# Four stacked graph attention layers: one merged stream of steps for all batches, with a table for every step's place

## The chip, the cores and the metric

The kernel runs on one core of a Trainium2 chip. Five engines work beside each other, each through its own list of instructions in order: TensorE (PE, matrix products; its weight loads are listed as PEld), VectorE (DVE), ScalarE (ACT), GpSimd (POOL) and SyncE (SP, which here only starts transfers). They meet through semaphores. The metric is the device time of one execution in microseconds (us), the median of several.

## What is computed

`x` has 16 batches of 512 nodes with 128 features; `adj` is a 512 by 512 matrix of small integers for each batch. Four layers follow one another, each on the layer norm of `x` with its negative part cut off, and each adds its result to `x`:

```python
h = relu(layernorm(x));  x = x + L0(h, adj)   # 4 weighted score matrices, chosen by adj == 1..4
h = relu(layernorm(x));  x = x + L1(h, adj)   # pairwise: leaky_relu(x_i + x_j) . Wa, 4 heads
h = relu(layernorm(x));  x = x + L2(h, adj)   # 8 heads, leaky_relu(s1_i + s2_j + b)
h = relu(layernorm(x));  x = x + elu(L3(h, adj))  # 1 head

# L1, the heavy one (x: batch, head, node, 32)
s = leaky_relu(x[:, :, :, None, :] + x[:, :, None, :, :], 0.2)
e = einsum('bhijk,hk->bhij', s, Wa); e = where(adj > 0, e, -inf)
out = einsum('bhij,bhjd->bhid', softmax(e), x)
```

Each of the other layers is likewise a masked softmax over 512 by 512 scores, times values. All of it is in float32, with masks and some broadcast rows in bfloat16. Here only the value 1 occurs in `adj` beside 0, but the kernel computes all four kinds.

## The kernel before, in words

A batch passes through three stages. **Early** is layer 0 and what layer 1 needs: `front` (layer norm, its transpose, products with the four vectors), four tiles of 128 rows (for each: four score matmuls into a bank, one copied by ACT and three chosen in by DVE with `copy_predicated`, then relu on ACT, maximum on DVE, exp on ACT, transpose on PE, copy on ACT, product with the values on PE, add on DVE), and the second norm with the projections `y4`, `y_bias`, `y_lift`, `y_row`, `parts_1`. All of early uses one PSUM bank, `early_bank`, so each use waits until the one before has been copied out. **Middle** is the pairwise layer 1: for 16 groups of 32 rows and 8 rounds each, a relu of `y4 + y_bias` is written for four heads to a ring in SBUF (`relu_s`, L681 on ACT and L912/L916 on DVE), and PE adds it over features with `slot_w` (`adds`); then per group `take` (ACT copy), `mirror` (DVE transpose of the symmetric part), `row_mask`, `row_exp`, `row_turn`, `row_copy`, and per four groups `attends` and `join`. The list `HEADS` says for each of the 104 rounds of the first 13 groups which heads DVE computes; the others are ACT's. **Late** is layers 2 and 3: 36 items (32 of layer 2, 4 of layer 3), each a score in one of two banks `z_bank`, relu (ACT L735), maximum (DVE L816), exp (ACT L744), reciprocal and accumulation (DVE L998, L1010), then transposes, products with values and adds, and `final`.

The order of the work is written out ahead. Each engine's work is a set of Python generators (chains), each of which yields a place, a number in a nominal period of 170, before each step; `merged` always goes on with the chain whose next place is lowest, and so lays one fixed list of instructions for each engine. The places come from formulas: constants such as `TILE0`, `RELU0`, `TO_TAKE` and `ITEM`, and for the relus the function `places()`. Each period is merged by itself: `period(b)` lays late and the end of the middle of batch b-1 (`in_part(..., tail)`), early of batch b+1 and the middle of batch b. Nothing of one period can stand ahead of anything of the period before. There are 18 such periods, from b = -1, which holds only early of batch 0, to b = 16, which holds only late of batch 15. The first and the last batch use the same places as all others.

Among banks: `turn_bank` and `value_bank` are shared by middle and late, and `use_before` finds from the places which use stands ahead of each, to wait for it. `sums_bank` (two), `mask_bank` and `z_bank` (two) belong to one purpose each. SP loads `adj` and `x` of batch b+1 in period b: `adj` when the last score of the batch before is made, `x` (into the one buffer `x_in`) when its last tile has been added.

Of the kernel before, what the change touches and what calls it, by code (L numbers as in the profile page):

```python
# [13 lines left out]
P = 128  # L14
BATCH, NODES, DIM = 16, 512, 128
TILES = NODES // P
KINDS = 4
# [24 lines left out]

PERIOD = 170.0
# [7 lines left out]
LAG = 2.97  # L51
LAG_BLOCK = 1.84
LAST = 164
HEAVY_FIRST = 23.93
HEAVY_LAST = 126
RATE = 0.55
SHARE_BEFORE = 0.499
SHARE_HEAVY = 0.547
SHARE_AFTER = 0.601
# [4 lines left out]


def places():

    cost = [2 * (170 + 0.69 * width(q)) if q < BLOCKS else max(3.1 * width(q), 200) for q in range(GROUPS)]
    total, done, out = ROUNDS * sum(cost), 0.0, []
    a, z = HEAVY_FIRST, HEAVY_LAST  # L70
    whole = a + (z - a) * RATE + (LAST - z)
    for q in range(GROUPS):
        for m in range(ROUNDS):
            at = whole * done / total
            if at > a:
                at = a + (at - a) / RATE
            if at > z:
                at = z + (at - z) * RATE
            out.append(max(at, out[-1] + (0.65 if q < BLOCKS else 0.5) if out else 0.0))
            done += cost[q]  # L80
    return out
# [26 lines left out]
RELUS, ADDS = [], []  # L108
for r, at in enumerate(places()):
    before, batches = ring_before(r)  # L110
    if RELUS:
        at = max(at, RELUS[-1] + 0.05)
        if not batches:
            at = max(at, ADDS[before // PAIR * PAIR + PAIR - 1] + 0.3)
    RELUS.append(at)
    ADDS.append(max(at + (LAG if r < ROUNDS * BLOCKS else LAG_BLOCK), ADDS[-1] + 0.05 if ADDS else 0.0))


HEADS, owed = [], 0.0
for r in range(ROUNDS * BLOCKS):  # L120
    HEADS.append([])
    for h in range(H1):
        owed += (SHARE_BEFORE if RELUS[r] < HEAVY_FIRST else SHARE_HEAVY if RELUS[r] < HEAVY_LAST else SHARE_AFTER)
        if owed >= 1.0:
            owed -= 1.0
            HEADS[-1].append(h)


TO_TAKE = 2.03
TO_MIRROR = 2.07  # L130
TO_MASKED = 3.15
ROW_STEP = 1.89
TO_EXP = 1.97
TO_TURN = 1.49
TO_COPY = 1.05
TO_ATTEND = 1.45
TO_JOIN = 2.67
TAKE = [ADDS[ROUNDS * q + ROUNDS - 1] + TO_TAKE for q in range(GROUPS)]
MIRROR = [at + TO_MIRROR for at in TAKE]
MASKED = []  # L140
for q in range(GROUPS):
    MASKED.append(max(TAKE[q] + TO_MASKED, MASKED[-1] + ROW_STEP if q else 0.0))
MASK = [max(MASKED[q] - 2.2, MASKED[q - 1] + 0.9 if q else 0.0) for q in range(GROUPS)]
EXPS = [at + TO_EXP for at in MASKED]
TURNS = [at + TO_TURN for at in EXPS]
COPIES = [at + TO_COPY for at in TURNS]
ATTEND = [COPIES[PER_TILE * t + PER_TILE - 1] + TO_ATTEND for t in range(TILES)]
JOIN = [at + TO_JOIN for at in ATTEND]


NORM0 = 0.273
TURN0 = NORM0 + 9.0
FIRST0 = 17.64
STEP0 = 25.4
SCORE = 3.27
RELU0 = 13.83
MAX0 = 16.7
EXP0 = 17.33
PT0 = 19.94
PTC0 = 20.29  # L160
ATT0 = 22.09
ADD0 = 24.2
TILE0 = [FIRST0 + STEP0 * t for t in range(TILES)]
MASKS0 = [4.0 + 1.5 * n for n in range(KINDS)]
MASK1 = 4.83
NORM1 = TILE0[-1] + ADD0 + 2.0
TURN1 = NORM1 + 9.0
STEP1 = 2.93
Y4 = [TURN1 + STEP1 * (h + 1) + 0.5 for h in range(H1)]
YBIAS = Y4[-1] + STEP1  # L170
LIFT = YBIAS + STEP1
VEC1 = LIFT + STEP1
YROW = VEC1 + STEP1
PARTS1 = YROW + STEP1 + 0.5

def clear(at, held, span):
    moved = True
    while moved:  # L180
        moved = False
        for first, last in held:
            for shift in (-PERIOD, 0.0, PERIOD):
                if at < last + shift + 0.1 and at + span > first + shift - 0.1:
                    at, moved = last + shift + 0.2, True
    return at


TURN_HELD = list(zip(TURNS, COPIES))
VALUE_HELD = list(zip(ATTEND, JOIN))  # L190
NORM2 = 17.01
STEP2 = 2.51
TURN2 = clear(NORM2 + 8.5, TURN_HELD, 2.0)
VEC2 = clear(TURN2 + 3.5, VALUE_HELD, 1.3)
PROJ2 = clear(VEC2 + 3.0, VALUE_HELD, 1.5)
PARTS2 = clear(PROJ2 + 4.0, VALUE_HELD, 1.5)
ITEM = [PARTS2 + 3.0 + STEP2 * n for n in range(ITEMS2)]
RELU2 = 1.33
MAX2 = 3.33
EXP2 = 4.41  # L200
RECIP2 = 6.17
SUM2 = RECIP2 + 0.3
TO_PT = 1.45
PT = [clear(ITEM[H2 * t + H2 - 1] + SUM2 + TO_PT, TURN_HELD, 1.5) for t in range(TILES)]
ATT = [clear(at + 3.0, VALUE_HELD, 2.0) for at in PT]
NORM3 = ATT[-1] + 2.5
TURN3 = clear(NORM3 + 6.5, TURN_HELD, 1.3)
VEC3 = clear(TURN3 + 2.5, VALUE_HELD, 1.3)
PROJ3 = clear(VEC3 + 2.5, VALUE_HELD, 1.5)
PARTS3 = clear(PROJ3 + 3.0, VALUE_HELD, 1.3)  # L210
STEP3 = 1.51
ITEM += [PARTS3 + 2.5 + STEP3 * t for t in range(TILES)]
RELU3 = 1.27
MAX3 = 2.96
EXP3 = 5.02
for t in range(TILES):
    PT.append(clear(max(ITEM[ITEMS2 + t] + 4.8, PT[-1] + 1.6, ATT[-1] + 0.1), TURN_HELD, 1.2))
    ATT.append(clear(PT[-1] + 2.4, VALUE_HELD, 1.4))
PTC = [at + (1.5 if n < TILES else 1.2) for n, at in enumerate(PT)]
ADD = [at + (2.0 if n < TILES else 1.4) for n, at in enumerate(ATT)]  # L220
FINAL = ADD[-1] + 0.5


class Uses:
# [8 lines left out]
    def upto(self, batch, name):  # L233
# [3 lines left out]
EARLY_USES = Uses(["turn0"] + [f"{what}{t}" for t in range(TILES)  # L237
                               for what in [*(f"score{k}." for k in range(KINDS)), "pt", "attn"]]
# [8 lines left out]

TURN_PLACES = {**{("middle", f"row{q}"): TURNS[q] for q in range(GROUPS)},
               **{("late", what): PERIOD + at for what, at in
                  [("turn2", TURN2), *((f"pt2.{t}", PT[t]) for t in range(TILES)),  # L250
                   ("turn3", TURN3), *((f"pt3.{t}", PT[TILES + t]) for t in range(TILES))]}}
VALUE_PLACES = {**{("middle", f"attend{t}"): ATTEND[t] for t in range(TILES)},
                **{("late", what): PERIOD + at for what, at in
                   [("vec2", VEC2), ("proj2", PROJ2), ("parts2", PARTS2),
                    *((f"attn2.{t}", ATT[t]) for t in range(TILES)),
                    ("vec3", VEC3), ("proj3", PROJ3), ("parts3", PARTS3),
                    *((f"attn3.{t}", ATT[TILES + t]) for t in range(TILES))]}}


def use_before(table, stage, name, batch):  # L260

    mine = table[stage, name]
    order = sorted((at + PERIOD * later - mine, which, later) for which, at in table.items()
                   for later in (-2, -1, 0, 1, 2))
    for at, which, later in reversed(order):
        if at >= 0:
            continue
        if 0 <= batch + later < BATCH:
            return which, later
    return None, 0  # L270
# [7 lines left out]
def merged(chains):  # L278

    waiting = []  # L280
    for n, chain in enumerate(chains):
        at = next(chain, None)
        if at is not None:
            waiting.append((at, n, chain))
    while waiting:
        at, n, chain = min(waiting)
        waiting.remove((at, n, chain))
        at = next(chain, None)
        if at is not None:
            waiting.append((at, n, chain))  # L290


def in_part(table, tail):

    return [(n, at - PERIOD * tail) for n, at in enumerate(table) if (at >= PERIOD) == tail]

# [25 lines left out]
def build(nc, x, adj, a_k, w1, wa, w2, a_w, a_b, w3, a1, a2, out):  # L322
    with ExitStack() as ctx:
# [74 lines left out]
        relu0 = pe_t[:, :, :].rearrange("p t i -> p (t i)")  # L398
# [27 lines left out]
        early_ready = sem("early_ready"); early_free = sem("early_free")  # L426
        turn_ready = sem("turn_ready"); turn_free = sem("turn_free")
# [23 lines left out]
        def bank_free(engine, table, free, stage, name, k):  # L451
            which, later = use_before(table, stage, name, k)
            if which is not None:
                semaphore, uses = free[which[0]]
                engine.wait_ge(semaphore, uses.upto(k + later, which[1]))

        def periods(period):

            for b in range(-1, BATCH + 1):
                period(b, b % 2)  # L460

        def has(b, later):
            return 0 <= b + later < BATCH

        @block.sync
        def _(sp):
            def load_adj(k):
                since(sp, masks0_ready, k * KINDS)
                since(sp, mask1_ready, k)
                since(sp, early_ready, EARLY_USES.upto(k - 1, f"score{KINDS - 1}.{TILES - 1}"))  # L470
                sp.dma_start(adj_i, adj[bass.ds(k, 1), :, :].rearrange(
                    "o (t p) j -> p (o t) j", p=P)).then_inc(adj_in, 16)
# [836 lines left out]
```

## Time and profile before

| | |
|---|---|
| median of 3 runs | 3289.83 us (3278.37 to 3298.12) |
| profiled execution | 3276.35 us, its span 3274.4 us |
| PE busy | 2738.0 us, 84% of the span |
| DVE busy | 2818.5 us, 86% |
| ACT busy | 2768.1 us, 85% |
| POOL busy | 151.8 us, 5% |
| transfers | 12 GB/s on the mean |

A stage is read from windows of the span. The copies of `y_bias` by ACT (L656), one for each batch, mark the start of that batch's middle: the first at 130.5 us, the next at 255.5, and the last, batch 15's, at 2960.1. Between the second and the last lie 14 periods. Idle time of an engine is listed with its releaser, the instruction for which it waited. Where a group of rows is called by a tile, buffer letters and numbers are left out, so all PSUM banks are called `bank`.

### The profile page before, as it was taken

The numbers are of one execution on the slowest core, as the hardware profiler recorded it, in microseconds if no ns is written. First come the engines' busy times: TensorE is split into PE (matmuls) and PEld (weight loads), VectorE is DVE, ScalarE is ACT, GpSimd is POOL, SyncE is SP. The second block draws the span as 40 slices with busy tenths as digits, with TensorE's granted clock in tenths as the row PEclk, the third lists the DMA queues.
The fourth block names the chain that finished last, engine by engine and source line by source line (L and its number), as shares of the span: only waits on it lengthen the run. The fifth ranks groups of instructions, "written<-read, shape, count | busy, mean of one in ns | idle before, by whom it ended". The sixth has DMA issues, their size and how long they took to land. (4 is left out here: it accounts for less than half of the span.)

```text
span 3274.4 us, 87843 instructions
## 1 busy us (share of the span) xinstructions
PE 2738.0 (84%) x33229; PEld 1309.2 (40%) x33229; DVE 2818.5 (86%) x8979; ACT 2768.1 (85%) x6050; POOL 151.8 (5%) x339
## 2 busy tenths in 40 slices
PE   4688888888888888888888888888898888888776
PEld 1234353433435343343434435353343534334242
DVE  2479989999898898989898898988989898997976
ACT  0488979889898998989899798988989899898966
POOL 1000000000000000000000000000000000000000
PEclk9999999999999999999999999999999999999987
DMA  0000000000000000000000000000000000000000
GB/s 19 17 24 2 17 12 1 18 11 18 12 14 15 1 18 11 18 12 10 19 2 18 12 17 12 1 18 11 18 12 14 15 1 18 11 2 12 1 12 4
DMA packets 30480, 39.39 MB, mean 12 GB/s; under 512 B 3048, under 2 KB 19824, under 8 KB 30064
## 3 DMA queue, kind: packets, MB, share of 16 engines
q1 hardware_dynamic: 30064, 33.78, 3.1%
q8 instruction: 269, 4.41, 0.5%
q14 instruction: 147, 1.20, 0.1%
HBM read 21.19 MB, written 4.19 MB: 8 GB/s over the span
## 5 line engine op out<-in xcount | busy, mean ns | idle before, releaser
L1061 PE MATMUL bank<-relu_s,slot_w 128*32 128x512 f32 (+3 forms) x16384 | 1195.1, 413 | 64.8 <-ACT relu_s L681 45.3
L681 ACT ACTIVATE relu_s<-y4b,y_biasb 128x512 f32<-128x512 f32 (+12 forms) x1472 | 749.1, 571 | 0.0
L681 ACT ACTIVATE relu_s<-y4a,y_biasa 128x512 f32<-128x512 f32 (+12 forms) x1472 | 746.0, 569 | 0.0
L1061 PEld LDWEIGHTS bank<-relu_s,slot_w 128*32 128x32 f32 x16384 | 408.9, 111 | 666.6 <-issue 361.8
L912 DVE TENSOR_SCALAR relu_s<-y4a,y_biasa 128x352 f32<-128x352 f32 (+12 forms) x1856 | 586.8, 376 | 15.7 <-ACT y_biasa L656 15.6
L912 DVE TENSOR_SCALAR relu_s<-y4b,y_biasb 128x352 f32<-128x352 f32 (+12 forms) x1856 | 588.6, 375 | 0.0
L816 DVE CUSTOM_DVE_ANT_0 ul<-ul,bank 128x512 f32<-128x512 f32 x576 | 392.7, 682 | 72.4 <-ACT ul L735 67.7
L744 ACT ACTIVATE ul<-ul,nmaxl 128x512 f32<-128x512 f32 x512 | 374.8, 732 | 16.0 <-DVE nmaxl L816 15.6
L735 ACT ACTIVATE ul<-bank 128x512 f32<-128x512 f32 x576 | 344.0, 597 | 31.0 <-PE bank L1061 30.8
L1061 PE MATMUL bank<-h_te,h_ak 128*128 128x512 f32 x512 | 295.3, 660 | 70.6 <-DVE score L867 35.7
L1010 DVE SCALAR_TENSOR_TENSOR acc<-ul,rinvl,acc 128x512 f32<-128x512 f32 x448 | 335.6, 749 | 11.9 <-DVE rinvl L998 0.2
L1061 PE MATMUL bank<-parts_l,pick 128*128 128x512 bf16 x576 | 226.6, 393 | 67.3 <-DVE nmaxl L816 66.0
L709 ACT COPY p_t<-bank 128x512 f32<-128x512 f32 x256 | 149.6, 584 | 108.5 <-PE bank L1087 108.3
L1061 PE MATMUL bank<-pick_c,parts_l 128*128 128x512 bf16 x576 | 225.3, 391 | 0.0
L939 DVE CUSTOM_DVE_ANT_0 e<-e,bank 128x512 f32<-128x512 f32 x256 | 175.0, 684 | 36.3 <-PE bank L1061 29.5
L700 ACT ACTIVATE e<-e,nmax 128x512 f32<-128x512 f32 x256 | 185.5, 725 | 21.4 <-DVE nmax L939 21.4
L1087 PE MATMUL bank<-ident,e 128*128 128x128 f32 x1024 | 170.5, 291 | 37.6 <-ACT e L700 23.1
L867 DVE COPY_PREDICATED score<-is_kind,bank 128x512 f32<-128x512 uint8 x192 | 139.6, 727 | 61.3 <-PE bank L1061 51.2
L1087 PEld LDWEIGHTS bank<-ident,e 128*128 128x128 f32 x1024 | 118.1, 146 | 153.5 <-ACT e L700 83.5
L1061 PE MATMUL bank<-hw,pl_t 128*128 128x129 f32 (+1 forms) x1024 | 161.2, 305 | 6.5 <-ACT pl_t L755 4.5
L1061 PEld LDWEIGHTS bank<-h_te,h_ak 128*128 128x128 f32 x512 | 84.4, 196 | 190.2 <-DVE score L867 76.2
L1061 PEld LDWEIGHTS bank<-hw,pl_t 128*128 128x128 f32 x1024 | 137.2, 208 | 48.1 <-issue 26.9
(193 smaller groups left out, 3263.2 us busy)
## 6 DMA issues: line engine op xcount, KB each, us to landing
h_ak<-in_adj SPq DMA_DIRECT2D x16, 1024.0 KB, 5.4
x_in<-in_x SPq DMA_DIRECT2D x16, 256.0 KB, 2.8
mask_l<-mask_1a SPq DMA_DIRECT2D x8, 512.0 KB, 3.1
out<-x_out SPq DMA_DIRECT2D x16, 256.0 KB, 2.3
mask_l<-mask_1b SPq DMA_DIRECT2D x8, 512.0 KB, 3.1
wa_quad<-in_L_gnn_Wa SPq DMA_DIRECT2D x16, 0.1 KB
w_sb<-in_L_gnn_W SPq DMA_DIRECT2D x3, 64.0 KB
ak_row<-in_L_gnn_a SPq DMA_DIRECT2D x4, 0.5 KB
```

Source lines behind the costliest of these rows:

```text
L681: s.activation(relu_at(r, h), y4[odd][:, h, GROUP * q:NODES], ACT.Relu, bias=y_bias[odd][:, h, r:r + 1]).then_inc(relu_act, 1)
L700: s.activation(e1[:, q, :], e1[:, q, :], ACT.Exp, scale=-1.0, bias=nmax1[:, q:q + 1]).then_inc(exp_ready, 1)
L709: s.copy(p1_t[:, q % PER_TILE, :, :].rearrange("p t i -> p (t i)"), turn_bank[:, :]).then_inc(row_copied, 1)
L735: s.activation(ul[:, n % USLOTS, :], z_bank[n % 2][:, :], ACT.Relu, scale=lift(SLOPE2 if layer == 2 else SLOPE3)).then_inc(relul_ready, 1)
L744: ins = s.activation(u, u, ACT.Exp, scale=-1.0, bias=nmaxl[:, n:n + 1], accum_out=rsuml[:, n:n + 1])
L816: return v_.tensor_tensor_reduce(to, lifted, u, -slope, BIG, ALU.add, ALU.min, nmax)
L867: v_.copy_predicated(score0[:, t % 2, :], is_kind[:, n - 1, t, :], early_bank[:, :]).then_inc(early_free, 1)
L912: v_.tensor_scalar(relu_at(r, h), y4[odd][:, h, GROUP * q:NODES], y_bias[odd][:, h, r:r + 1], 0.0, ALU.add, ALU.max).then_inc(relu_dve, 1)
L939: v_.tensor_tensor_reduce(e1[:, q, :], e1[:, q, :], mask_bank[:, :], -1.0, BIG, ALU.add, ALU.min, nmax1[:, q:q + 1]).then_inc(masked, 1)
L1010: v_.scalar_tensor_tensor(to, u, rinvl[:, n:n + 1], to, ALU.mult, ALU.add).then_inc(acc_ready, 1)
L1061: return T.matmul(o, l, r, start=start, stop=stop, skip_group_check=True)
L1087: ins = T.transpose(to[:, tile(t)], src[:, tile(t)], ident[:, :])
```

## The change

- `periods` and `period` go. `all_batches` gives `merged` the chains of all 16 batches at once, early of batch k starting at 170k, middle at 170(k+1), late at 170(k+2). Steps of neighbouring batches can now stand between each other in any order; a chain may have places below 0 or above 170.
- The formulas of places go. A table `PLACES` gives for each engine and chain the place of each step as a number (1147 of them). Early of batch 0 has rows of its own there (`... first`), and so has late of batch 15 (`... last`).
- `HEADS` is derived from a tuple `DVE_HEADS`: DVE takes the last 1, 2 or 3 heads of each round.
- Layer 0 of batch 0 uses four banks, `z_bank` and `sums_bank`, one for each tile, with semaphores `first_ready` and `first_free` of their own, and its scores and turned weights lie in rows of `e1` in place of `score0` and `pe_t`. Early is split in `front`, `layer0.0` to `layer0.3` and `back`, so the tiles can be interleaved. `early_use` says which bank and count a use has.
- Where a wait was for the last tile, `load_adj`, `load_x`, `masks` and `back` now wait for all four (`early_made`, `early_taken`).
- `use_before` is replaced by `in_front`, which finds the use ahead from the table.

```diff
-            def periods(period):
-                for b in range(-1, BATCH + 1):
-                    period(b, b % 2)
+def all_batches(places, early, middle, late):
+    chains = []
+    for k in range(BATCH):
+        for start, stage, own in ((k, early, " first" if k == 0 else ""), (k + 1, middle, ""),
+                                  (k + 2, late, " last" if k == BATCH - 1 else "")):
+            for name, chain in stage(k, k % 2):
+                chains.append((PERIOD * start, name, places[name + own], chain))
+    return chains

-SHARE_BEFORE = 0.499
-SHARE_HEAVY = 0.547
-SHARE_AFTER = 0.601
+DVE_HEADS = (1, 2, 2, 2, 2, 2, 2, 1, 2, 2, 2, 2, 2, 2, 2, 1, 2, 2, 2, 3, 2, 3, 2, 2, 3, 2, 2, 2, 2, 2, 2, 1, 2,
+             2, 2, 2, 2, 3, 2, 2, 2, 2, 2, 2, 2, 3, 2, 2, 2, 2, 2, 2, 2, 2, 2, 2, 2, 2, 2, 1, 2, 2, 2, 2, 2, 2,
+             2, 2, 2, 2, 2, 2, 2, 2, 2, 2, 2, 3, 2, 3, 2, 3, 2, 3, 2, 3, 2, 3, 2, 3, 2, 3, 2, 3, 2, 3, 2, 2, 3,
+             2, 3, 2, 3, 2)
+HEADS = [range(H1 - n, H1) for n in DVE_HEADS]

+PLACES = {
+    "pe": {
+        "layer0.0 first": (97.299, 97.452, 98.313, 100.094, 103.787, 122.837),
+        "layer0.1 first": (97.309, 97.462, 98.323, 100.104, 111.637, 131.824),
+        "layer0.2 first": (97.319, 97.472, 98.333, 103.521, 130.952, 168.998),
+        "layer0.3 first": (97.329, 97.488, 102.369, 103.531, 134.538, 169.008),
+        "back first": (169.018, 169.019, 169.02, 169.021, 169.022, 169.023, 169.024, 169.025, 169.026, 169.027),
...
+    "act": {
+        "relus": (-6.977, -5.338, 2.674, 6.104, 6.105, 8.28, 13.879, 13.88, 13.881, 13.882, 14.497, 18.551, 18.552,
...
+    "dve": {
+        "masks": (-3.709, 3.825, 10.561, 11.709, 11.71),
+        "front": (-10.142, 1.027, 13.431, 13.432, 13.433, 21.856, 21.857),
...

+        FIRST_BANKS = [*z_bank, *sums_bank]
+        def early_use(k, name):
+            left = len(TILE_USES) * TILES
+            for t in range(TILES):
+                for n, what in enumerate(TILE_USES):
+                    if k == 0 and name == f"{what}{t}":
+                        return FIRST_BANKS[t], first_ready[t], first_free[t], n
+            count = EARLY_USES.before(k, name)
+            return early_bank, early_ready, early_free, count - left if k or name != "turn0" else count
+        def early_taken(engine, k, name):
+            if k >= 0:
+                bank, ready, free, count = early_use(k, name)
+                engine.wait_ge(free, count + 1)
+        def scores0(k, t):
+            return e1[:, 2 * t, :] if k == 0 else score0[:, t % 2, :]

             def load_x(k):
-                since(sp, early_free, EARLY_USES.upto(k - 1, "attn3"))
+                for t in range(TILES):
+                    early_taken(sp, k - 1, f"attn{t}")
```

## Rows read from the trace of the kernel before

**Rows 1.** The page's first part: each engine's busy time, share and instructions.
```profile
PE 2738.0 (84%) x33229; PEld 1309.2 (40%) x33229; DVE 2818.5 (86%) x8979; ACT 2768.1 (85%) x6050; POOL 151.8 (5%) x339
```
**Rows 2.** L656 (the `y_bias` copies): count, ns, first and last start us.
```profile
L656 ACT COPY y_biasa<-bank x8: 585/585/586, 130.5 to 2768.5; 128x512 f32<-128x512 f32 x8
L656 ACT COPY y_biasb<-bank x8: 585/585/586, 255.5 to 2960.1; 128x512 f32<-128x512 f32 x8
```
**Rows 3.** Busy time by windows: from:to, length, each engine busy; granted clock, DMA share, GB/s.
```profile
36.00:61.00 25.00, 15.76 (x26) 5.32 (x24) 4.60 (x10) 3.10 (x5) 0.00 (x0) 1.00 0.00 0
118.00:131.00 13.00, 9.77 (x40) 2.76 (x38) 0.00 (x0) 2.81 (x5) 0.00 (x0) 1.00 0.00 0
131.00:256.00 125.00, 108.84 (x1220) 43.95 (x1224) 100.83 (x307) 106.12 (x219) 4.68 (x7) 0.95 0.05 16
643.00:2573.00 1930.00, 1666.49 (x20558) 801.41 (x20551) 1744.68 (x5543) 1715.09 (x3751) 84.96 (x185) 0.96 0.04 13
1614.00:1630.00 16.00, 13.84 (x406) 10.89 (x406) 12.72 (x42) 8.09 (x16) 0.00 (x0) 1.00 0.01 3
2960.00:3175.00 215.00, 171.01 (x2660) 87.34 (x2656) 178.81 (x590) 184.05 (x412) 6.14 (x17) 0.95 0.03 9
3000.00:3120.00 120.00, 91.96 (x957) 34.44 (x950) 104.24 (x315) 116.59 (x253) 2.39 (x6) 0.95 0.01 2
3175.00:3274.40 99.40, 60.51 (x228) 28.49 (x228) 58.51 (x179) 54.40 (x119) 4.42 (x12) 0.67 0.01 3
3188.00:3238.00 50.00, 34.01 (x107) 9.70 (x104) 45.99 (x131) 42.58 (x99) 0.00 (x0) 0.70 0.00 1
```
**Rows 4.** Timeline, the first batch's first tile: start, length, instruction, idle before it.
```profile
35.35 2.08 PE L1061 MATMUL bank<-h_te,h_ak 128*128 128x512 f32 x2 [3.16 <-DVE h_ak L857]
37.22 0.63 PE L1061 MATMUL bank<-mask_one,far_b 128*128 128x512 bf16 x1
...
47.24 0.72 DVE L867 COPY_PREDICATED score<-is_kind,bank 128x512 f32<-128x512 uint8 x1 [2.44 <-PE bank L1061]
...
50.33 1.12 PE L1087 MATMUL bank<-ident,score 128*128 128x128 f32 x4 [3.34 <-ACT score L642]
...
52.12 2.09 PE L1061 MATMUL bank<-h_row,pe_t 128*128 128x129 f32 x8 [0.68 <-ACT pe_t L646]
```
**Rows 5.** Timeline, the end of the first batch's layer 0 and its first relu.
```profile
111.73 0.87 DVE L826 BATCH_NORM_STATS2 statse<-x_aa 128x6 f32<-128x128 f32 x4
...
131.15 0.49 DVE L912 TENSOR_SCALAR relu_s<-y4a,y_biasa 128x512 f32<-128x512 f32 x1 [15.58 <-ACT y_biasa L656]
```
**Rows 6.** L1061's score and value products: ns min/median/max, first and last start.
```profile
L1061 PE MATMUL bank<-h_te,h_ak x512: 592/592/1222, 35.4 to 2912.0; 128*128 128x512 f32 x171
L1061 PE MATMUL bank<-h_row,pe_t x512: 272/275/583, 52.1 to 2925.9; 128*128 128x129 f32 x171
```
**Rows 7.** The relus of the ring by shape: busy us, mean ns, idle before.
```profile
L681 ACT ACTIVATE relu_s<-y4a,y_biasa 128x512 f32<-128x512 f32 x136 | 87.8, 713 | 0.0
L681 ACT ACTIVATE relu_s<-y4a,y_biasa 128x256 f32<-128x256 f32 x104 | 44.7, 497 | 0.0
L912 DVE TENSOR_SCALAR relu_s<-y4b,y_biasb 128x512 f32<-128x512 f32 x120 | 51.2, 479 | 0.0
L912 DVE TENSOR_SCALAR relu_s<-y4b,y_biasb 128x256 f32<-128x256 f32 x152 | 44.1, 344 | 0.0
```
**Rows 8.** Who waited for whom, 643 to 2573 us: total us, times, longest.
```profile
DVE rinv L875 <- PE bank L1061: 32.6, 10, 3.3
DVE ul L816 <- ACT ul L735: 32.6, 44, 2.2
...
ACT p_t L709 <- PE bank L1087: 72.4, 55, 3.1
ACT pl_t L755 <- PE bank L1087: 26.2, 30, 1.5
...
PE bank L1061 <- DVE nmaxl L816: 50.6, 60, 2.7
```
**Rows 9.** The chain that ended last, one step of VectorE's queue.
```profile
3245.38 0.02 DVEq L836
```

More of the change, by code:

```diff
@@ L167 @@
[L167 to L186, printed above, removed]
@@ L189 @@
[L189 to L204, printed above, removed]
@@ L260, in use_before, with in_front @@
[L260 to L270, printed above, removed]
+def in_front(uses):
+    order = [use for at, use in sorted(uses)]
+    return dict(zip(order[1:], order))
@@ new lines, in uses @@
+def uses(name, steps):
+    own = PLACES["pe"]
+    return [(PERIOD * (k + 1 + (stage == "late")) + at, (stage, steps[n], k))
+            for k in range(BATCH) for stage in ["late" if name.startswith("late") else "middle"]
+            for n, at in enumerate(own.get(f"{name} last", own[name]) if k == BATCH - 1 else own[name]) if n in steps]
+LATE_LAYERS = [(layer, t) for layer in (2, 3) for t in range(TILES)]
+TURN_FRONT = in_front(uses("row_turn", {q: f"row{q}" for q in range(GROUPS)})
+                      + uses("late_fronts", {0: "turn2", 4: "turn3"})
+                      + uses("late_attends", {2 * n: f"pt{layer}.{t}" for n, (layer, t) in enumerate(LATE_LAYERS)}))
@@ L280, in merged @@
     waiting = []
[L281 to L284, printed above, removed]
+    for n, (start, name, places, chain) in enumerate(chains):
+        if next(chain, "over") is None:
+            waiting.append((start + places[0], n, 0))
     while waiting:
[L286 to L295, printed above, removed]
+        first = min(waiting)
+        waiting.remove(first)
+        _, n, step = first
+        start, name, places, chain = chains[n]
+        if next(chain, "over") is None:
+            waiting.append((start + places[step + 1], n, step + 1))
+def all_batches(places, early, middle, late):
[6 more added lines that the diff above has]
+    return chains
 STARS = [(q, m) for q in range(BLOCKS) for m in range(ROUNDS)]
@@ L1126, in early, with back, use @@
+            def back(k, odd):
+                def use(name):
+                    bank, ready, free, count = early_use(k, name)
+                    since(pe, free, count)
+                    return bank, ready
+                yield
                 pe.wait_ge(xn_ready[0], 2 * k + 2)
[L1127 to L1128 removed]
+                bank, ready = use("turn1")
+                turn(bank, rows(x_norm[0][:, :, :])).then_inc(ready, 1)
```

753 lines of the change are left out of this document (381 added, 372 removed), and 33 rows, old and new, of the table PLACES.

## The prediction

> **What bounds the kernel now.** I read the page's busy shares first: three engines at 84 to 86% and transfers idle [rows 1], so no engine is full and none can be left out. The `y_bias` copies cut the span [rows 2]: 130.5 us until batch 0 can start its pairwise layer, 125.0 us for the period after it, then (2960.1 - 255.5) / 14 = 193.2 us for each full period, and 314.3 us from 2960.1 to the end. Then the windows [rows 3]. In ten full periods DVE is busy 174.5 us of each 193, ACT 171.5, PE 166.6: idle 18.5, 21.5 and 26.4. The list of waits [rows 8] shows what this idle time is: ACT waits for transposes (72.4 us over ten periods before `row_copy`, 26.2 before the late copies), DVE for attention sums (32.6) and for a relu of ACT (32.6), PE for maxima of DVE (50.6). The longest single wait is 3.3 us. These are waits of lists in fixed order, each engine in turn standing before a step whose input is not there while other work lies behind it. So full periods are bound by the order, with DVE's and ACT's sums as the floor.
>
> The ends are bound by latency. From 35.35 to 111.73 us the first batch's layer 0 goes through one bank: 76.4 us for four tiles [rows 4, 5], in a stretch where PE is busy 15.8 of 25 us and ACT and DVE nearly idle [rows 3]. From 111.73 to 131.15 the second norm and the projections follow. At the end the last batch's late stage stands alone from 3175: 99.4 us, its 32 items paced by DVE, 46.0 of 50 us busy [rows 3].
>
> **The change, part by part.**
>
> *Four banks for batch 0.* The table's order on PE is: score 0 of all four tiles, score 1 of all four, then scores 2 and 3, then transposes and value products. No score waits for a copy of the one before it, since three other tiles lie between. At the durations of this stretch, a first score with its mask takes 37.22 + 0.63 - 35.35 = 2.5 us, another some 2.05, a transpose 1.12, a value product 2.09 [rows 4]. PE is then the bound: 4 x 2.5 + 12 x 2.05 = 34.6, then 4 x 1.12 + 4 x 2.09 = 12.8 with the softmax steps of the last tile (47.24 to 50.33, 3.1 us) hidden beneath the earlier tiles' products, and 0.6 for the last add: 48.0 in place of 76.4, so -28.4 us. But these durations are the slow ones: a score matmul takes 592 ns in the median and up to 1222, a value product 275 and up to 583 [rows 6]. The granted-clock column reads 1.00 here and does not tell it; the durations do: this is the lower level, 1.2 GHz, with PE busy 63% in small pieces. With the four tiles PE works without a gap. If it rises to 2.4 GHz after the four first scores: 10 + 12 x 1.18 (twice 592 ns) = 24.2, the last tile's softmax 3.1, now only partly covered, four halved value products and a transpose 5.6, add 0.6: 33.5, so -42.9. I take -40, nearer the second, since the stretch has 34 us of unbroken matmuls; ends -28 and -45.
>
> The Trainium skill bears on this place (TensorE: Matmul & The Clock Gate, "Part 1: The HAM clock gate"): the array runs at half clock by default and after idleness, and at full clock once it has been kept busy. By that rule this term is the -43; without a rise it is the -28. The trace agrees so far as its slow matmuls (1222 against 592 ns) stand in a stretch with gaps.
>
> *Batch 0's back and first period.* The chain from 111.73 to 131.15 keeps its steps. DVE is idle in 118 to 131 [rows 3]; the table lets it do batch 1's first norm and one mask there, which is 3.7 us of work moved out of a period in which DVE has 24 us free: worth 0 to 3.7, I take -1. POOL meets batch 1's `norms` before batch 0's `split`; its input is there by then, as `x` is loaded during the projections. The SP queue keeps its order.
>
> *The heads.* Before, DVE has 232 of a batch's 416 relus, now 221 (both counted from the lists). Thirteen go to ACT at a total width of 4128 and two come back at 352: net 11 instructions of 3776 columns. ACT costs 281 ns and 0.844 ns a column, from 713 ns at 512 and 497 at 256; DVE 209 ns and 0.527 [rows 7]. So ACT gains 11 x 0.281 + 3776 x 0.000844 = 6.3 us of work in each batch and DVE loses 4.3. ACT then has 171.5 + 6.3 = 177.8 us in a full period and DVE 170.2: ACT is the longer engine, and the floor of a period rises from 174.5 to 177.8.
>
> *The order in a full period.* This is the large term and the uncertain one. No row shows what a new order costs, so it is bounded: below by ACT without idle time, 177.8 (-15.4 a period), above by ACT keeping its 21.5 us idle, 199.3 (+6.1). One hole can be followed. Around the change of batches (1614 to 1630) ACT is busy 8.1 of 16 us while PE is busy 13.8 [rows 3]: the last four groups of a batch go serially through take, mask, exp, transpose and copy, and relus of the next batch may not stand ahead of them. The table puts ACT's relus of the next batch's first two rounds at -7.0 and -5.3: five instructions, 3.6 us, into that hole. Their buffers of the ring are free (their last use is rounds 96 and 100 of 128), and their inputs are made before. It also moves `row_copy` up to 9 places behind its transpose where it was 1, which works on the 72.4 us of waits, and groups items and relus in runs of two to four. For the rest, I read the steps as small shifts of the old ones, all in one direction that the waits ask for. I take ACT's idle time as 9.9: half of the hole's 7.9, and about half of the other 13.6 less one. The period is then 187.7, -5.5, and for 14 periods -77. Ends for the likely case: 184.0 to 191.5, -129 to -24.
>
> *Batch 15's middle* (2960 to 3175, no early work in it): ACT is full from 3000 to 3120, 116.6 of 120 [rows 3], so its 6.3 us are paid there, and the holes at the two borders give some back: 0, between -6 and +6.
>
> *Batch 15's late stage* keeps its instructions and is paced by DVE; its table changes when the value products come. -1, between -4 and +3.
>
> *More waits.* DVE now waits for four tiles where it waited for one, twice a batch: six more waits at 0.02 us, the queue step's length [rows 9], or up to 0.1: +2 to +10 in all where DVE is behind; I take +2.
>
> Sum: -40 - 1 - 77 + 0 - 1 + 2 = -117, and 3276.35 - 117 = 3159 for an execution like the profiled one. That one lay 13.5 us under the median of the runs; I put the same on top: 3172.
>
> **The rivals.** (a) *The order pays fully*: period at or below 184, ACT idle 6 us. For it: the longest waits are over 3 us and few instructions are needed to fill them; against: ACT, DVE and PE fill 10 us stretches in turns, so idle time of one is often work of the other. At 183.5: -136 in place of -77, 3113. (b) *Only the ends pay*: the new order trades one wait for another and the period stays at 193. For it: ACT's added 6.3 us eat what the holes give, and at this fill each shift uncovers the next. 3172 + 77 = 3249. (c) *ACT becomes the bound and it gets slower.* Mechanism: the 11 heads moved to ACT lengthen stretches where ACT is already full (3000 to 3120 is such a one), the adds on PE then wait for ACT's relus, DVE waits behind for its sums. Price: 6.3 us a period while the idle time stays. It decides from ACT idle time above 18 us: then the period is over 193.2 + 40/14 = 196.1 and the 40 us of the first batch are eaten. With all 21.5 kept: +6.1 x 14 = 85, less 40, 3335. Against it: the border hole is open to ACT, and DVE, for which ACT waits at second hand, is 4.3 us lighter. (d) *The four banks don't raise the clock*: +12 on any case, inside the ranges.
>
> **How the numbers follow.** My forecast 58%, with its own range 3115 to 3228. Rival (a) 20%, (b) 14%, (c) 8%. The range 3095 to 3252 holds the forecast, (b), and (a) but for its lowest part; (c) lies outside. Half a per cent of 3290 is 16 us, about what a measurement of this kernel can tell from no change: the forecast, (a) and nearly all of (b) are faster by more than this, 90%; (c) is split between no change 4% and slower 6%.
>
> **What would show it.** The first `y_bias` copy at some 90 us rather than 130.5, the score matmuls there falling from 1.0 us to 0.59 after the first few; a distance of the `y_bias` copies of 187 to 188 over 14 periods; ACT busy 178 and DVE 170 in each, with ACT's waits for transposes well under 7 us; the 16 us around the border with ACT busy over 11; the last 99 us as they were. It would be wrong if the period stays above 191, or if the waits of DVE for ACT's relus grow by what ACT saves.

## The result and the profile after

The changed kernel takes 3058.28 us (median of 4 runs, 3054.11 to 3063.09) where the kernel before took 3293.17 in the same session: ratio 0.9294, 95% interval 0.9259 to 0.9329. It is 235 us faster; 118 were forecast, and the time lies 37 us below the range. The profiled execution took 3054.11 us, its span is 3052.3 us.

The page's first part of the changed kernel, against [rows 1]:

```profile
PE 2615.8 (86%) x33229; PEld 1302.2 (43%) x33229; DVE 2733.1 (90%) x8803; ACT 2828.7 (93%) x6226; POOL 153.2 (5%) x339
```

PE issues as many instructions as before and is busy 122 us less; 176 instructions (11 in each batch) have gone from DVE to ACT. ACT is now the fullest. The products of `adds` alone cover 709 us of ten full periods where they covered 747: a record is little shorter (407 ns in the mean, 415 before), so most of it is that more of them overlap with the next. The granted clock over these periods is 0.98 where it was 0.96 [rows 3]. Whether the higher clock is only a result of the shorter waits or adds something of its own was not tested.

The `y_bias` copies (L709 in the changed kernel), against [rows 2]:

```profile
L709 ACT COPY y_biasa<-bank x8: 576/577/586, 79.9 to 2569.5; 128x512 f32<-128x512 f32 x8
L709 ACT COPY y_biasb<-bank x8: 576/577/578, 198.8 to 2753.3; 128x512 f32<-128x512 f32 x8
```

They cut the gain of 222 us between the two spans into four parts:

| part | before | after | change | forecast |
|---|---|---|---|---|
| start to batch 0's `y_bias` | 130.5 | 79.9 | -50.6 | -40 |
| first period | 125.0 | 118.9 | -6.1 | -1 |
| 14 full periods | 193.2 each | 182.5 each | -150 | -77 |
| batch 15's `y_bias` to the end | 314.3 | 299.0 | -15.3 | -1 |

Windows of the changed kernel (from:to, length, PE, PEld, DVE, ACT, POOL busy; granted clock, DMA share, GB/s), against [rows 3]: the first batch's layer 0, ten full periods, 16 us around a border between batches, batch 15's middle, and the last 97 us:

```profile
36.00:61.00 25.00, 22.70 (x84) 12.09 (x82) 13.22 (x30) 9.52 (x16) 0.00 (x0) 1.00 0.13 43
...
564.00:2389.00 1825.00, 1610.80 (x20715) 804.30 (x20717) 1697.04 (x5457) 1759.40 (x3878) 86.04 (x190) 0.98 0.04 13
...
1664.00:1680.00 16.00, 14.19 (x426) 11.29 (x422) 14.11 (x56) 13.07 (x26) 2.10 (x6) 1.00 0.01 3
...
2753.00:2955.00 202.00, 161.45 (x2604) 84.54 (x2604) 168.61 (x559) 186.47 (x417) 8.19 (x17) 0.97 0.03 10
2955.00:3052.30 97.30, 55.19 (x228) 28.53 (x228) 58.00 (x182) 53.36 (x119) 4.44 (x12) 0.78 0.01 3
```

In a full period ACT is busy 175.9 us of 182.5 and DVE 169.7: idle 6.6 and 12.8, where it was 21.5 and 18.5. Around the border ACT is busy 13.1 of 16 us where it was 8.1 [rows 3]; the emptiest 16 us of this border, 1673 to 1689, still have it busy for 12.2. Inside a period it is without a gap for most of 120 us; two windows of it:

```profile
1780.00:1790.00 10.00, 8.25 (x52) 3.06 (x53) 10.00 (x30) 10.00 (x24) 0.00 (x0) 1.00 0.18 44
1790.00:1800.00 10.00, 6.91 (x58) 3.27 (x56) 9.22 (x30) 10.00 (x25) 0.00 (x0) 1.00 0.17 63
```

The list of waits for 564 to 2389 us (total us, times, longest), against [rows 8]:

```profile
ACT p_t L762 <- PE bank L1132: 26.1, 32, 1.6
...
DVE ul L862 <- ACT ul L785: 32.1, 61, 1.3
DVE rinv L906 <- PE bank L1106: 22.6, 12, 2.1
...
PE bank L1132 <- ACT e L753: 51.0, 39, 2.2
PE bank L1106 <- DVE nmaxl L862: 26.9, 47, 1.1
```

ACT's wait for the transposes has gone from 72.4 to 26.1 us in ten periods. DVE waits for ACT's relus as much as before in total, but 61 times for at most 1.3 us in place of 44 times for up to 2.2. PE now waits longest for ACT's exp (51.0 us, 10.5 before), but its idle time fell too, from 26.4 to 21.4 us a period.

### The profile page after: what moved, and what is told of

The parts are those of the page before. It is cut to its first block and busy times, and to the rows that moved or that the text cites. A ratio compares the mean times of both kernels' runs of the same rounds, so it can differ in the third digit from the quotient of the medians.

```text
span 3052.3 us, 87932 instructions
## 1 busy us (share of the span) xinstructions
PE 2615.8 (86%) x33229; PEld 1302.2 (43%) x33229; DVE 2733.1 (90%) x8803; ACT 2828.7 (93%) x6226; POOL 153.2 (5%) x339
## 5 line engine op out<-in xcount | busy, mean ns | idle before, releaser
L1106 PE MATMUL bank<-relu_s,slot_w 128*32 128x512 f32 (+3 forms) x16384 | 1136.2, 407 | 58.1 <-ACT relu_s L734 27.1
L734 ACT ACTIVATE relu_s<-y4b,y_biasb 128x512 f32<-128x512 f32 (+12 forms) x1560 | 779.1, 615 | 0.0
L734 ACT ACTIVATE relu_s<-y4a,y_biasa 128x512 f32<-128x512 f32 (+12 forms) x1560 | 774.8, 606 | 0.0
L1106 PEld LDWEIGHTS bank<-relu_s,slot_w 128*32 128x32 f32 x16384 | 421.8, 111 | 599.9 <-issue 303.8
L965 DVE TENSOR_SCALAR relu_s<-y4a,y_biasa 128x448 f32<-128x448 f32 (+12 forms) x1768 | 539.0, 373 | 14.2 <-ACT y_biasa L709 10.7
L965 DVE TENSOR_SCALAR relu_s<-y4b,y_biasb 128x448 f32<-128x448 f32 (+12 forms) x1768 | 539.5, 372 | 0.0
L862 DVE CUSTOM_DVE_ANT_0 ul<-ul,bank 128x512 f32<-128x512 f32 x576 | 382.6, 679 | 72.2 <-ACT ul L785 68.5
L785 ACT ACTIVATE ul<-bank 128x512 f32<-128x512 f32 x576 | 342.9, 627 | 13.6 <-PE bank L1106 11.4
L1106 PE MATMUL bank<-h_te,h_ak 128*128 128x512 f32 x512 | 275.4, 623 | 21.8 <-ACT score L670 15.4
L1106 PE MATMUL bank<-hw,pl_t 128*128 128x129 f32 (+1 forms) x1024 | 141.6, 281 | 8.6 <-ACT pl_t L805 7.0
L898 DVE COPY_PREDICATED score<-is_kind,bank 128x512 f32<-128x512 uint8 x180 | 132.2, 735 | 13.1 <-PE bank L1106 11.3
L1106 PEld LDWEIGHTS bank<-parts_l,pick 128*128 128x128 bf16 x576 | 57.3, 99 | 201.2 <-DVE nmaxl L862 144.6
```

Source lines behind the costliest of these rows:

```text
L734: s.activation(relu_at(r, h), y4[odd][:, h, GROUP * q:NODES], ACT.Relu, bias=y_bias[odd][:, h, r:r + 1]).then_inc(relu_act, 1)
L785: s.activation(ul[:, n % USLOTS, :], z_bank[n % 2][:, :], ACT.Relu, scale=lift(SLOPE2 if layer == 2 else SLOPE3)).then_inc(relul_ready, 1)
L862: return v_.tensor_tensor_reduce(to, lifted, u, -slope, BIG, ALU.add, ALU.min, nmax)
L898: v_.copy_predicated(score, is_kind[:, n - 1, t, :], bank[:, :]).then_inc(free, 1)
L965: v_.tensor_scalar(relu_at(r, h), y4[odd][:, h, GROUP * q:NODES], y_bias[odd][:, h, r:r + 1], 0.0, ALU.add, ALU.max).then_inc(relu_dve, 1)
L1106: return T.matmul(o, l, r, start=start, stop=stop, skip_group_check=True)
```

## The experiments

Times are medians of four executions (ten for DVE thinned in the kernel before); a ratio is to the kernel before in the same session, with its 95% interval. The changed kernel's is 0.9294. The kernel before lay between 3281 and 3293 us from session to session, so differences in us between two sessions are good to some 10 us. Periods are read from the `y_bias` copies of one profiled execution each. Executions of one kernel differ by 2 to 26 us, the latter being 1.7 us a period.

**The old places in the merged stream.**

```diff
-PLACES = {table}                      # all chains but the first batch's
+PLACES = {the formulas' values: TILE0, RELUS, ADDS, TAKE, ITEM, ...}
-HEADS = [range(H1 - n, H1) for n in DVE_HEADS]
+HEADS = the list of the kernel before
-                                  (k + 2, late, " last" if k == BATCH - 1 else "")):
+                                  (k + 2, late, "")):
```

> One merged stream, but the old formulas' places and the old split of heads for every batch; only the first batch keeps its four banks and its own rows of the table. Theory A (the order of single steps, found in the table, gives the shorter period; merging alone gives nothing): the y_bias copies stay 192 to 194 us apart, batch 0 is ready at about 80 us, some 3240 us in all. Rival B (what pays is that steps may stand across the border of two periods, which the merged stream already allows): period 188 or below, under 3180 us.

Measured: 3219.7 us, ratio 0.9804 (0.9771 to 0.9838). Its copies:

```profile
L637 ACT COPY y_biasa<-bank x8: 586/586/587, 80.2 to 2709.3; 128x512 f32<-128x512 f32 x8
L637 ACT COPY y_biasb<-bank x8: 586/587/587, 200.8 to 2900.5; 128x512 f32<-128x512 f32 x8
```

The start is the changed kernel's, 80.2 us; the period is (2900.5 - 200.8) / 14 = 192.8, where it was 193.2. Its four executions lie 26 us apart, so these 0.4 can't be told from nothing. Theory A holds here, B does not in this form.

**No step ahead of its period.**

```diff
-                chains.append((PERIOD * start, name, places[name + own], chain))
+                own_places = places[name + own]
+                if not own:
+                    own_places = [max(at, 0.0) for at in own_places]
+                chains.append((PERIOD * start, name, own_places, chain))
```

> The changed kernel, but no step may stand ahead of its own period: every place below 0 of the table (ACT's first two rounds of relus, DVE's first norm and first mask, POOL's norm) is raised to 0. Rival B (filling the border hole): those 3.6 us of relus and what follows them are lost in each of 15 periods, 40 to 60 us, some 3110 us; the window around the border shows ACT idle again. Theory A: the hole is one of many, the loss is under 20 us, 3060 to 3078.

Measured: 3115.11 us, ratio 0.9492 (0.9476 to 0.9509). Its ACT waits in ten of its periods:

```profile
ACT e L749 <- PE bank L1109: 27.5, 10, 4.2
ACT e L756 <- DVE nmax L995: 23.5, 16, 2.5
```

The second is 8.7 us in the changed kernel, and the first 5.2. The hole at the border is open again; around one of its borders ACT is busy 7.5 of 16 us, much as in the kernel before (8.1), around the next 9.9:

```profile
1508.00:1524.00 16.00, 12.13 (x392) 10.17 (x384) 11.72 (x45) 7.47 (x16) 1.01 (x1) 1.00 0.02 4
```

The period is 186.3, 3.9 longer. So rival B was right in size: five of the 781 places of a batch, which the table puts across the border, carry 3.9 of the 10.7 us. The other 6.5 (192.8 to 186.3) come from the order inside, together with the new choice of heads. The number of heads is tested below. That DVE takes the last heads of a round, where it took mostly two apart such as 0 and 2 or 1 and 3, was not tested by itself.

**Which of the steps ahead.**

```diff
-                if not own:
+                if not own and (name == "relus"):
```

> The changed kernel with only ACT's first two rounds of relus kept out of the period before (places -7.0 and -5.3 raised to 0); DVE's and POOL's early steps stay ahead. Theory B1 (the relus ahead are what fills the hole): most of the 57 us of the version without any step ahead, 40 to 57, some 3105 us. Rival B2 (it is DVE's first norm and mask, with which the next batch's chain starts): under 20 us, 3060 to 3075.

Measured: 3090.35 us, ratio 0.9422 (0.9401 to 0.9442), period 184.5. Between the profiled executions of the changed kernel and of the two variants, 32.5 of the 58.6 us are ACT's two rounds of relus (2.1 us a period); the rest (1.8) is DVE's mask and norm with POOL's norm. Neither B1 nor B2: the sum is shared.

**The steps ahead, in the old order.**

```diff
 # the merged stream with the old places, as above, and
+F["act"]["relus"] = (-6.977, -5.338) + F["act"]["relus"][2:]
+F["dve"]["masks"], F["dve"]["front"], F["pool"]["norms"] = the table's
```

> The merged stream with the old formulas' places and the first batch's four banks, to which only the steps ahead of the border are added: the table's places for ACT's first two rounds of relus, DVE's masks and front and POOL's norms. If what stands across the border has a worth of its own, it gives here the same 3.9 us a period, 55 us: 3165. If it is worth something only in the table's order (theory A, the order is one whole), the gain is under 20 us or none: 3200 to 3230.

Measured: 3192.39 us, ratio 0.9726 (0.9697 to 0.9755), between the two expectations. The profiled execution has a period of 190.4, 2.4 us less, but it was the fastest of its kernel by 12 us; by the medians it is 27 us over 15 periods, 1.8 each (26 us by the ratios). The edit takes over the whole rows `masks`, `front` and `norms`, not only their first places, which lie ahead of the border. So these rows have a worth of their own in the old order, some half of the 3.9 us that the five places have in the table.

**The old split of heads.**

```diff
-HEADS = [range(H1 - n, H1) for n in DVE_HEADS]
+HEADS = [range(H1 - len(h), H1) for h in the old HEADS]    # 232 relus a batch on DVE, not 221
```

> The changed kernel with the number of DVE's relus in each round as before (232 a batch in place of 221; DVE +4.3, ACT -6.3 us of work in a period). Rival C (the split is part of the gain): 30 us or more slower, period 184.5 or more, since DVE then has 174 of 182 us. Theory A: the order carries the gain, the split is worth under 15 us either way.

Measured: 3060.84 us, ratio 0.9323 (0.9304 to 0.9342), period 182.5. The split in the changed kernel is worth nothing: its interval against 0.9294 is within 0.5%. DVE is then busy 171.5 us of a period and ACT 171.5, by this window:

```profile
564.00:2390.00 1826.00, 1603.92 (x20734) 803.83 (x20733) 1715.95 (x5567) 1715.92 (x3769) 84.52 (x190) 0.98 0.04 13
```

ACT has 4.4 us less work than in the changed kernel, DVE 1.8 more, and the period did not move. The two may cancel each other, DVE's added work standing in the stretches where ACT's is taken away; no run shows this by itself.

**One bank for the first batch.**

```diff
-                    if k == 0 and name == f"{what}{t}":
+                    if False:                       # the one early bank
-        for start, stage, own in ((k, early, " first" if k == 0 else ""), (k + 1, middle, ""),
+        for start, stage, own in ((k, early, ""), (k + 1, middle, ""),
```

> The changed kernel, but batch 0's layer 0 uses the one early bank and the places of all other batches. The first y_bias copy comes at about 130 us in place of 79.9, the score matmuls there take 1.0 us each again, and the whole is 48 to 52 us slower if nothing later makes up for it; if the later periods absorb part of it, 20 to 45.

Measured: 3113.41 us, ratio 0.9485 (0.9465 to 0.9504): 55 us slower by the medians (63 by the ratios), batch 0 ready at 131.3, 51.4 us later, with a period of 182.7. The gain of the four banks goes through to the end undiminished, and adds to that of the order.

**Thinner relus on ACT, and on DVE, in the changed kernel.**

```diff
+                        w = 8 if k and r % 5 == 0 and h == mine[0] else width(q)       # ACT
-                        s.activation(relu_at(r, h), y4[odd][:, h, GROUP * q:NODES], ACT.Relu,
+                        s.activation(relu_at(r, h)[:, 0:w], y4[odd][:, h, GROUP * q:GROUP * q + w], ACT.Relu,
```

> The changed kernel, but from batch 1 on ACT writes only 8 columns of the first of its relus in every fifth round (21 of 195 relus of a batch; the output is not the reference's). ACT has some 6 us less work in a period, all instructions and waits stay. If ACT's own work bounds the period (busy 175.9 of 182.5), the period falls by 4 to 6, 60 to 85 us in all, 2985. If the period is bound by chains between engines in the given order, it falls by under 2: 3030 to 3058.

> The same for DVE: 8 columns only in the first of its relus in every fifth round, some 3.5 us less work for DVE in a period (the output is not the reference's). If ACT bounds the period: no change, within 5 us of 3058. If chains between engines bind it, DVE's part of them is worth about as much as ACT's: 1 to 3 us a period, 15 to 40 us.

Measured: ACT thinned 3002.23 us, ratio 0.9154 (0.9134 to 0.9173), period 178.7; DVE thinned 3050.35 us, ratio 0.9294 (0.9271 to 0.9317), period 182.4. The windows, ACT thinned, then DVE thinned:

```profile
560.00:2349.00 1789.00, 1567.26 (x20511) 810.28 (x20714) 1689.47 (x5464) 1704.13 (x3881) 86.09 (x190) 0.98 0.04 14
```
```profile
560.00:2390.00 1830.00, 1588.73 (x20577) 808.46 (x20779) 1669.74 (x5476) 1764.77 (x3895) 85.93 (x190) 0.98 0.04 13
```

ACT is busy 170.2 us a period, 5.7 less, and the period is 3.75 shorter, just under what was expected if ACT's own work sets the period: of the work taken from ACT, two thirds came back. DVE has 3.3 less and the period 0.1. Less work on DVE gives nothing here.

**The same in the kernel before.** The same two edits, in the order before.

> The kernel before with ACT's relus thinned as in the run on the changed kernel (from batch 1 on, 8 columns only in its first relu of every fifth round; the output is not the reference's). In the changed kernel this took 3.75 us off the period. If chains between engines in the old order set the period before: under 2.2 us a period, 3255 or above. If ACT's own work set it before as much as after: 3.5 us or more, 3235 or below.

> The kernel before with DVE's first relu of every fifth round thinned to 8 columns from batch 1 on (the output is not the reference's). In the changed kernel this gave 0.1 us a period. If DVE, the busier engine before, bounded the period: 2 to 3.5 us a period, 3240 to 3260. If chains set it: 0 to 2, more likely near ACT's value in the run beside.

Measured: ACT thinned 3259.91 us, ratio 0.9915 (0.9893 to 0.9937), 28 us; DVE thinned 3282.05 us, ratio 0.9972 (0.9958 to 0.9987), 9 us. In the changed kernel thinning ACT gave 0.9154 / 0.9294, 1.5%, some 46 us. The copies with ACT thinned in the kernel before:

```profile
L656 ACT COPY y_biasa<-bank x8: 587/587/588, 130.5 to 2754.7; 128x512 f32<-128x512 f32 x8
L656 ACT COPY y_biasb<-bank x8: 587/587/588, 255.6 to 2945.4; 128x512 f32<-128x512 f32 x8
```

The period is (2945.4 - 255.6) / 14 = 192.1, 1.1 us shorter, for 4.6 us less work of ACT (166.9 us busy in a period, not 171.5). By the whole time it is 28 us over 15 periods, 1.9 each. Measured in the same two ways, the changed kernel gives back 3.75 and 3.1 of 5.7 us. So of ACT's work a quarter to two fifths stood on the path before, and a half to two thirds do now; of DVE's little stood there before (0.6 us a period by the whole time, none by the copies) or after. What set the rest of the period before was the work of neither engine by itself. That it was the chains between them, and that these are what the table shortened, fits the waits that have gone; no run takes out one such chain alone.

**The last batch with everyone's places.**

```diff
-                                  (k + 2, late, " last" if k == BATCH - 1 else "")):
+                                  (k + 2, late, "")):
```

> The changed kernel, but late of batch 15 has the places of all other batches. From the last y_bias copy to the end the changed kernel takes 299.0 us, the kernel before 314.3. If the last batch's own rows of the table bring this, some 10 us or more come back, 3068 or above; if the order shared by all batches brings it (batch 15's middle took 201.7 where it took 214.8), the change is under 4 us, 3055 to 3062.

Measured: 3069.46 us, ratio 0.9347 (0.9329 to 0.9364), 11 us slower by the medians, 17 by the ratios. In the profile 14.3 us are in the last stage, whose window is 111.6 us where it was 97.3 (and 99.4 before [rows 3]):

```profile
2755.00:2957.00 202.00, 160.46 (x2558) 85.38 (x2579) 168.06 (x555) 186.24 (x416) 8.19 (x17) 0.95 0.03 10
2957.00:3068.60 111.60, 63.36 (x245) 32.53 (x249) 59.02 (x182) 54.45 (x119) 4.42 (x12) 0.64 0.01 3
```

Batch 15's own rows of the table mostly repair what its order costs where late stands alone. Against the kernel before, the gain at the end is mainly that of batch 15's middle.

**Keeping TensorE busy at the start.**

```diff
+            def keep_busy(k, count):
+                for n in range(count if k == 0 else 0):
+                    mm(mask_bank[:, :], ident_b[:, :], pick[:, 0:4, :].rearrange("p h i -> p (h i)"))
...
+                keep_busy(k, 7)      # behind the first transpose; 2 behind turn1 and each y{h}
```

> The changed kernel with products on TensorE that no one reads, for batch 0 alone: seven of 512 columns behind the first transpose, two behind each product of the projections. If gaps in TensorE's work keep it at the lower level there, the first score takes half the 2.08 us, and each of the five projection steps loses some 0.9 us: batch 0 ready at 73 to 76 us in place of 79.9, 3 to 7 us in all, 3053. If not, the added products only delay: 80 to 82.

Measured: 3057.11 us, ratio 0.9308 (0.9292 to 0.9324); batch 0 is ready at 74.5 us, 5.4 earlier. The timeline of this kernel shows a projection and the products added behind it:

```profile
67.00 1.12 PE L1106 MATMUL bank<-h_te,w_rep 128*128 128x512 f32 x2
67.96 0.59 PE L1106 MATMUL bank<-pick,ident_b 128*128 128x512 bf16 x2
68.80 1.13 PE L1106 MATMUL bank<-h_te,w_rep 128*128 128x512 f32 x2 [0.24 <-ACT y4a L706]
```

In the changed kernel the same pair takes 2.07 us:

```profile
69.54 2.07 PE L1106 MATMUL bank<-h_te,w_rep 128*128 128x512 f32 x2 [0.68 <-ACT y4a L706]
```

The granted clock agrees, in windows of the changed kernel (the first) and of this one (the other two):

```profile
67.00:80.00 13.00, 10.12 (x40) 3.01 (x40) 1.84 (x5) 2.45 (x5) 1.59 (x1) 0.50 0.00 0
...
64.00:67.00 3.00, 3.00 (x5) 0.80 (x5) 1.94 (x6) 0.79 (x2) 2.06 (x1) 0.55 0.00 0
67.00:75.00 8.00, 6.69 (x45) 2.54 (x44) 0.67 (x3) 2.27 (x4) 0.00 (x0) 1.00 0.00 0
```

In both kernels PE stands idle for some 4.6 us ahead of the second transpose, and the clock is at the lower level behind it. In the changed kernel PE then works 2.07 us and waits 0.68, over and over, and stays at that level to the end of the chain; with the added products PE works without a gap from 63.8 to 67.0 us and is back at 2.4 GHz. The 5.4 us can't be found in the whole, where run and run differ by as much.

**More heads on DVE.**

```diff
-DVE_HEADS: rounds 7, 15, 31, 59: 1
+DVE_HEADS: rounds 7, 15, 31, 59: 2                              # plus4
+DVE_HEADS: rounds 31, 59: 2; 34, 50, 66: 3                      # plus5, where ACT is full
+DVE_HEADS: as plus5, and rounds 28, 39, 55, 73: 3               # plus9
```

> The changed kernel with four more relus of a batch on DVE (rounds 7, 15, 31 and 59, where DVE has one). ACT has 2.6 us less work in a period, DVE 1.8 more. The slopes measured by thinning (ACT 5.7 us less: 3.75 off the period; DVE 3.3 less: 0.1) would give up to 1.7 a period, 24 us, 3034. If DVE is next behind ACT in the same stretches, as with the old split that gave nothing: within 8 us of 3058.

> The changed kernel with five more relus on DVE, all in the stretch where ACT is full (rounds 31, 34, 50, 59 and 66; ACT 2.9 us less, DVE 2.0 more in a period). If ACT's full stretch sets the period: 1.9 a period or less, 20 to 27 us, 3033. If DVE's work in that stretch is on the same chains: within 8 us of 3058 or slower.

> The changed kernel with nine more relus on DVE, all where ACT is full (the five of heads_plus5 and one each in rounds 28, 39, 55 and 73). Five gave 1.7 us a period. If ACT still sets the period: another 1.3 a period, 18 us, 3010. If DVE is level with ACT by now: 3025 to 3040; if it has become the later one in that stretch: 3040 or above.

Measured: 3047.93 us, ratio 0.9277 (0.9261 to 0.9292), period 182.3; 3028.65 us, ratio 0.9227 (0.9206 to 0.9249), period 180.7; 3022.64 us, ratio 0.9196 (0.9174 to 0.9218), period 180.0. Where a head goes seems to decide: three of the five that gave 1.7 us a period stand elsewhere than in the four that gave 0.1, and the two kernels' intervals lie apart. Four more gave another 0.7 by the copies, less than the 1.3 expected if ACT alone set the period. The window of the last kernel:

```profile
564.00:2364.00 1800.00, 1592.82 (x20728) 800.21 (x20728) 1712.77 (x5554) 1724.25 (x3793) 85.91 (x190) 0.99 0.04 14
```

ACT and DVE are busy 172.4 and 171.3 of 180.0. With nine more heads the kernel is 1.1% faster than the changed one (0.9196 against 0.9294) and, of those that keep all of the work, the fastest here.

## Why the prediction was wrong

**The full period, the step that failed.** The prediction says: "I take ACT's idle time as 9.9: half of the hole's 7.9, and about half of the other 13.6 less one", and from that 187.7. ACT's idle time fell from 21.5 to 6.6, and its work rose by 4.4, not 6.3: 182.5. The period is mis-sized by 5.2 us, 3.3 of them by the halving and 1.9 by the price of the heads. Over 14 periods that is 73 of the 105 us by which the profiled execution missed the 3159 forecast for it. Halving a gap was a guess between bounds that stood 21.5 us apart, and no row stood behind it. The direction was right, and so was the mechanism as far as the runs show it: neither ACT's nor DVE's own work set the period before (thinning gave back 1.1 to 1.9 of 4.6 us on ACT and 0.6 or less on DVE), and the border was a hole (3.9 us a period from steps put across it). ACT's wait before `row_copy` fell by 46 us in ten periods; it is still 59.6 with the old places in the merged stream, so the table's order took most of it off, but what `row_copy`'s own places are worth was not tested. What was not seen is how much more than half such a table can fill. Rival (a), 20%, was the case that came; its period, 183.5, was right within 1 us and its idle time of 6 us within 0.6. Its total of 3113 was 55 us too long, mostly since the gains at the two ends were put too low in it as well.

One reading behind this was not exact: the longest single wait in the ten periods is 3.6 us, not 3.3 (PE for the maximum of DVE L939, ten times, 33.4 us in all, and ACT for the sums behind L693). No term hangs on it.

**The hole.** It was priced at 4 us of ACT's idle time. ACT's part is 4 to 5 us in the window (8.1 to 12.2 or 13.1 busy). The worth of all steps put across the border is 3.9 us a period: 2.1 for ACT's relus, 1.8 for DVE's mask and norm with POOL's norm. I had left DVE's early mask and norm at nothing in full periods.

**The heads.** Too dear by 1.9 us on ACT. The rows' mean durations are not what a relu costs in a row of relus:

```profile
1670.80 3.18 ACT L734 ACTIVATE relu_s<-y4b,y_biasb 128x512 f32<-128x512 f32 x5
...
1636.92 4.69 ACT L734 ACTIVATE relu_s<-y4a,y_biasa 128x224 f32<-128x224 f32 x12
```

Five relus of 512 columns take 3.18 us, 0.64 each, where the mean duration is 0.71 [rows 7]; twelve of 224 take 4.69, 0.39 each. Each begins before the one ahead has ended. The Trainium skill states this (ScalarE: Activation LUTs, "What ACT_TABLE_LOAD costs": back-to-back ACTIVATEs overlap by some 93 ns), and the trace agrees: (5 x 0.714 - 3.18) / 4 = 98 ns, with 0.714 the mean of the 512-column relus of the changed kernel. For 11 relus more this makes 1.1 of the 1.9 us; the other 0.8 stay open.

DVE was forecast at 170.2 us a period and has 169.7, which is partly luck. With the old number of heads in the new order it is busy 171.5, so the split takes 1.8 off it, not 4.3, and the other 3.0 of the 4.8 us went with the order: a relu's record is as long as before (374 ns in the mean, 376 to 378 before), but 1160 of them cover 354.5 us of ten periods where they covered 368.2. The table lays them in longer rows, in which neighbours overlap; the prediction names these runs and had no term for them. That ACT "is the longer engine" was right. Rival (c), that the heads moved to ACT lengthen stretches where it is already full and slow the kernel, has no price as a whole, since the old split takes the same time; but in such a stretch five relus moved back to DVE gave 1.7 us a period, so its mechanism is there.

**The first batch.** -40 was forecast, -50.6 measured. The mechanism is as told; two sizes were off:

```profile
35.30 2.08 PE L1106 MATMUL bank<-h_te,h_ak 128*128 128x512 f32 x2 [2.96 <-DVE h_ak L926]
...
39.73 1.22 PE L1106 MATMUL bank<-h_te,h_ak 128*128 128x512 f32 x2
...
42.08 10.79 PE L1106 MATMUL bank<-h_te,h_ak 128*128 128x512 f32 x24
...
61.10 0.87 DVE L872 BATCH_NORM_STATS2 statse<-x_aa 128x6 f32<-128x128 f32 x4
```

The matmuls get faster at the third score, PE having worked without a gap since 35.30, not after the fourth. With this and the overlap of neighbouring records the four first scores take 6.8 us (35.30 to 42.08) where the sum has 10. And 24 records take 10.79 us, 0.45 each, where the sum has 0.592 [rows 6]: that is a record's length, which overlaps with the next. Twelve scores are then 10.8 and not 14.2 us. The rest takes 8.2 where 9.3 were worked out, so layer 0 lasts 25.8 us and not 33.5. The term of 5.6 in that sum doesn't come out of its rows: four halved value products and a transpose are 4 x 2.09 / 2 + 1.12 = 5.3. The rise to 2.4 GHz that the prediction weighed came. Even with the end of the range at -45 I stayed short of the measured value, since it too was made of record lengths, and my own -40 had gone back from the -42.9 of the sum.

**First period and end.** -1 and -6.1; -1 and -15.3. Both are priced as if the order gave nothing there. Batch 15's middle (2960.1 to its last `join` at 3173.99, now 2753.3 to 2954.91) took 213.9 us and takes 201.6: 12.3 us less, much as a full period's 10.7, where I had set ACT's added work against the holes and taken 0. Another 3.0 us are in the late stage behind it.

**The waits added** were put at +2 us; no run takes them out, so that term stays untested. **The offset** of 13.5 us between profiled execution and median, put on top of the sum, was 4.2 here.

## What to carry to other kernels

Idle time that a profile lists on every engine in turn is a question to the order, and what an order can give is better asked by an experiment than halved: make one engine's instructions thinner with all waits left, and see how much of it the period follows. Done on the kernel before as well, it would have told ahead of the change that little of either engine's work was on the path. A few steps of the next batch, placed into the hole where the last batch drains, were worth over a third of what the whole table gave a period. Where two engines share a kind of work, move it in the stretch where one is full: five relus moved there from ACT to DVE gave 1.7 us a period, eleven spread by the old formula gave nothing.

## What the runs showed of the hardware

A sum over recorded lengths overstates work that runs in a row: by 0.14 us of 0.59 for a float32 matmul record on TensorE (24 of them in 10.79 us), by some 0.1 of 0.71 for a relu on ScalarE (five in 3.18 us).

TensorE stays at 1.2 GHz through a chain in which it works 2.07 us and waits 0.68; with two short products in each gap it is at 2.4 GHz and the same matmuls take 1.12 us. The granted-clock column tells this level only later in the execution: it reads 0.50 for this chain in the changed kernel (67 to 80 us). It reads 1.00 for the same chain in the kernel before (118 to 131 us [rows 3]), and in both for the first scores, whose records show the lower level too. At the start of a kernel the durations are the surer sign.

An engine's work can be without effect when it shrinks (DVE 3.3 us less in a period: 0.1), although it is busy for 93% of the time.
